# A graph-attention layer and a slice-mixing layer on one core: three reorderings behind the last block

### What is the reference?

```python
x = x + gnn(layernorm(x), adj, W_gcn, W_att, a_att)          # x: 8192 x 128, adj: 8192 x 8192 int32
x = x + ffn(layernorm(x)[None], ...)[0]

def gnn(x, adj, ...):                                          # c = 1
    h = logmap0(expmap0([0, logmap0(x)[:, 1:] @ W_gcn])) @ W_att
    e = h @ a_att[:F] + (h @ a_att[F:]).T
    att = softmax(where(adj > 0, e, MASK_FILL), axis=1)
    emb = proj(elu(att @ h))
    return expmap0(sigmoid(logmap0(emb)))                      # log factor, sigmoid, sinh and cosh of the norm

def ffn(x, ...):                                               # 8 heads of 64, 64 slices
    fx = (x @ W_fx.T + b_fx) per head;  xm = (x @ W_x.T + b_x) per head
    sw = softmax((xm @ W_slice.T + b_slice) / temperature)     # 8192 x (8 x 64) slice weights
    st = (sw.T @ fx) / (sw.sum(0) + 1e-5)                      # 64 tokens of 512, summed over all rows
    ot = hydra(st, ...)                                        # small mixer over the 64 tokens
    return (sw @ ot) @ out_w.T + out_b
```

### Which lines change?

Four moves in the tail, none of which adds or removes an operation. POOL takes the roots of block 15's norm before it prepares the bias weights. ScalarE copies block 14's turned rows behind block 15's squares and two items; its sigmoid of block 15 stands behind four items and no longer six, and three items (before: one) stand between the sigmoid and the exponentials of the norm. TensorE turns two items before block 14's rows. VectorE works block 15's elu before block 14's layer norm, and the log factor before the lower part of block 13's slice weights.

```diff
--- before.py
+++ after.py
@@ -845,8 +845,8 @@
                 deviation(d)
                 keep_factor(d)
                 round_weights(d - 1, 1)
+                norm_roots(e)
                 prepare_bias()
-                norm_roots(e)
                 pool.memset(x1n_late[:, :, 0], 1.0).then_inc(s_x1c, 1)
                 prepare_masks()
                 sigmoid_roots(e)
@@ -1054,7 +1054,6 @@
                         last = act.activation(ex[:, a, 1:D], last_means(h)[:, i, 1:D], ACT.Exp,
                                               scale=c4[:, R_RS, a:a + 1])
                     last.then_inc(s_la, 1)
-                copy_x1nH(d)
                 for h in range(2):
                     act.wait_ge(*((s_y, NSB) if h else (s_ld, LD_ELU)))
                     for a in range(PAIR * h, PAIR * h + PAIR):
@@ -1062,10 +1061,13 @@
                 last.then_inc(s_sy, 1)
                 act.wait_ge(s_sy, NSB)
                 act.activation(c4[:, R_Q1, :], c4[:, R_Q, :], ACT.Copy, bias=1.0).then_inc(s_q1, 1)
-                copies(6)
+                copies(2)
+                copy_x1nH(d)
+                copies(2)
                 sigmoid(e)
+                copies(1)
                 exp_logits(d, 0)
-                copies(1)
+                copies(2)
                 exp_norm(e)
                 exp_logits(d, 1)
                 copies(3)
@@ -1399,8 +1401,8 @@
                         last = mm(last_means(h)[:, i, :], accS[:, a * P:(a + 1) * P], WAe[:, :])
                     last.then_inc(s_lp, 1)
                 split_slices(d - 1, 0)
+                turns(2)
                 turn_x1n(d)
-                turns(2)
                 logits(d, 0, e)
                 turns(2)
                 logits(d, 1, NSB)
@@ -1981,7 +1983,6 @@
                 for h in range(2):
                     dve.wait_ge(s_lp, LP_AGGREGATE[h])
                     dve.reciprocal(c4[:, R_RS, PAIR * h:PAIR * h + PAIR], last_means(h)[:, :, 0]).then_inc(s_ld, 1)
-                b.layernorm()
                 for h in range(2):
                     r = slice(PAIR * h, PAIR * h + PAIR)
                     dve.wait_ge(s_la, LA_EXP[h])
@@ -1991,9 +1992,10 @@
                         last = stt(out=yy[:, k, 1:D], in0=last_means(h)[:, i, 1:D], scalar=c4[:, R_RS, k:k + 1],
                                    in1=ex[:, k, 1:D], op0=ALU.mult, op1=ALU.max)
                     last.then_inc((s_ld, s_y)[h], 1)
+                b.layernorm()
                 b.lower_half()
+                a.log_factor()
                 Second(NSB - 3).lower_weights(1)
-                a.log_factor()
                 b.logits(0)
                 b.logits(1)
                 z.sinh()
```

### Where does the old version spend its time?

One profiled execution on the slowest core, in us unless ns is written; L12 is line 12 of the kernel. 1 busy time (PEld: TensorE's weight loads), 2 busy tenths in 40 slices (PEclk: granted clock), 3 DMA queues, 4 the chain that ended last, 5 costly groups with the idle time before them and its releaser, 6 DMA issues.

```text
span 933.9 us, 18732 instructions
## 1 busy us (share of the span) xinstructions
PE 888.3 (95%) x6013; PEld 714.4 (76%) x6013; DVE 759.1 (81%) x1466; ACT 692.3 (74%) x1157; POOL 280.4 (30%) x209
## 2 busy tenths in 40 slices
PE   6759999999999999999999999999999998789998
PEld 6637677777777777777777777777777776569998
DVE  5989556898989898989898899999998988754334
ACT  4348588979797979797978888888879794633331
POOL 0054013233333333343334242434243435300000
PEclk9869999999999999999999999999999998899999
DMA  6948999999999999999999999999999984126862
GB/s 204 362 188 334 395 357 400 409 395 410 412 410 412 409 413 409 412 410 412 410 412 409 413 410 411 412 411 411 411 412 410 412 300 161 56 95 252 308 207 91
DMA packets 92748, 326.08 MB, mean 349 GB/s; under 512 B 7816, under 2 KB 13320, under 8 KB 88864
## 3 DMA queue, kind: packets, MB, share of 16 engines
q1 hardware_dynamic: 85936, 301.41, 82.5%
q10 hardware_dynamic: 6768, 24.12, 6.4%
HBM read 301.39 MB, written 24.12 MB: 349 GB/s over the span
## 4 chain that ended last, share of the span: by engine, by line
PE 87%; DVE 7%; ACT 3%; issue 1%; DMA 1%; POOL 1%; SPq 0%; DVEq 0%; POOLq 0%; ACTq 0%
PE acc L1155 50%; PE pair L1155 14%; PE tp L1238 12%; PE pST L1155 5%; PE tp L1572 2%; ACT adjT L1002 1%; DVE vst L1614 1%; PE tp L1306 1%; PE tp L1155 1%; DVE xst L1608 1%; DMA xs<-in_x_dram 1%; PE pair L1269 1%; DVE mask L1655 0%; PE tp L1163 0%; ACT yy L930 0%
## 5 line engine op out<-in xcount | busy, mean ns | idle before, releaser
L1002 ACT ACTIVATE adjT<-tp 128x1024 fp32r<-128x1024 uint8 x512 | 493.7, 1035 | 53.2 <-PE acc L1155 46.3
L1155 PE MATMUL acc<-adjT,ghi 128*128 128x512 f32 x1024 | 425.3, 415 | 5.6 <-ACT adjT L1002 3.0
L1155 PE MATMUL acc<-adjT,glo 128*128 128x512 f32 x1024 | 403.3, 394 | 0.0
L1655 DVE TENSOR_SCALAR mask<-adj 128x2048 uint8<-128x2048 int32 x256 | 328.1, 1306 | 14.8 <-PE tp L1238 12.9
L1155 PEld LDWEIGHTS acc<-adjT,ghi 128*128 128x128 f32 x1024 | 193.8, 189 | 41.2 <-issue 3.5
L1155 PEld LDWEIGHTS acc<-adjT,glo 128*128 128x128 f32 x1024 | 194.2, 190 | 33.6
L1238 PEld LDWEIGHTS tp<-identb,mask 128*128 128x128 bf16 x2048 | 117.0, 99 | 71.1 <-issue 58.7
L1238 PE MATMUL tp<-identb,mask 128*128 128x128 bf16 x2048 | 160.7, 222 | 2.1 <-DVE flag L1745 2.1
L757 POOL TENSOR_TENSOR sw<-es,r 128x1024 f32<-128x1024 f32 x29 | 77.2, 2664 | 80.0 <-DVE r L1908 78.7
L717 POOL TENSOR_TENSOR c<-c,expo 128x8 f32<-128x8 f32 x16 | 36.4, 2278 | 118.5 <-ACT yy L930 118.5
L712 POOL TENSOR_TENSOR c<-c,expo 128x8 f32<-128x8 f32 x16 | 29.1, 1816 | 101.8 <-ACT c L920 98.9
(11 more groups left out here) (376 smaller groups left out, 1127.8 us busy)
## 6 DMA issues: line engine op xcount, KB each, us to landing
adj<-in_adj_dram SPq DMA_DIRECT2D x128, 2048.0 KB, 12.0
slice_weights_scratch<-sw ACTq DMA_DIRECT2D x15, 1024.0 KB, 8.0
swl<-slice_weights_scratch SPq DMA_DIRECT2D x9, 1024.0 KB, 7.1
inT<-slice_weights_scratch SPq DMA_DIRECT2D x6, 1024.0 KB, 6.9
xs<-in_x_dram SPq DMA_DIRECT2D x16, 256.0 KB, 6.6
xin<-in_x_dram ACTq DMA_DIRECT2D x16, 256.0 KB, 7.1
x_scratch<-x ACTq DMA_DIRECT2D x16, 256.0 KB, 6.4
out_dram<-lg SPq DMA_DIRECT2D x16, 256.0 KB, 2.6
```

Of the source, the lines that this page charges most:

```text
L1002: act.activation(adjT[:, n % NAT, :], tp8[m % NTP][:, n % GPM, :], ACT.Copy, bias=-FLOOR)\
L1155: return pe.matmul(out_ap, lhsT, rhs, start=start, stop=stop)
L1655: ts(mask[:, h % NMB, :, :], adjb[q % NBUF].rearrange("p (a h j) -> p a h j", a=TA, h=MPQ)[:, :, h % MPQ, :], 0, FLOOR, ALU.is_gt, ALU.add ...
```

### How long did it take before?

| | us |
|---|---|
| median of 3 runs (930.73 to 935.53) | 934.65 |
| the profiled execution's own time | 935.67 |
| its span | 933.9 |
| PE busy | 888.3 (95%) |
| DVE busy | 759.1 (81%) |
| ACT busy | 692.3 (74%) |
| POOL busy | 280.4 (30%) |

### Faster or slower?

The kernel needs nearly the same time, 0.31% less.

| | before | after |
|---|---|---|
| median of 15 runs each | 934.31 us (930.36 to 935.75) | 930.7 us (927.22 to 933.31) |
| ratio | | 0.9969, 95% interval 0.9954 to 0.9984 |
| span of the profiled execution | 933.9 us | 927.9 us |
| TensorE busy | 888.3 us | 887.7 us |

A forecast was written before the change was run, and what follows sets the result against it. TensorE was taken to bound the kernel over the adjacency blocks, with the change acting behind them on block 15's chain. Sigmoid 3.7 us earlier, 1.2 given back: 934.65 - 2.5 = 932.2 us, range 929.4 to 934.8.

The forecast's parts named there:

- the one that counts more: ScalarE's sigmoid of block 15 waits for the fourth turned weight alone, starting at about 791.2, 3.7 us earlier.
- The elu ahead of the layer norm: VectorE: block 14's 2.57 us layer norm leaves the front of block 15's elu, which ends near 782.5 to 783.
- the lower half of block 14: VectorE: now ahead of the log factor, waiting for a layer norm, turn and ScalarE copy; put at 786.2.
- the log factor: VectorE, behind the lower half of block 14: ends near 789.4 instead of 791.73.
- What is given back behind the sigmoid: ScalarE: three copies and a 1.04 us exponential before the exponentials of the norm give back 1.2 of 3.7 us.
- the forecast of the sum: Whole kernel: 3.7 us gained at the sigmoid, 1.2 given back, 2.5 us remain, so 932.2 us.
- a little delay of block 14's logits: TensorE: slight delay, no size given, allowed for in the sigmoid's start at about 791.2.
- The bias weights behind the roots: POOL: the reorder frees nothing, as POOL had waited 2.91 us for ScalarE there.
- The way to slower: TensorE's granted clock falls and stays low through block 15's logits, ending at 936.5 us; chance of slower 0.05.

### Why was the prediction right, and which terms were off?

The kernel took 930.7 us at the median where 934.31 us were measured before, 3.6 us less (the ratio of 0.9969 makes it 2.9 us, between 1.5 and 4.3). Forecast were 932.2 us, 2.5 us less, with a range of 929.4 to 934.8.

**The main cause is that block 15's sigmoid no longer waits on ScalarE behind the copies of two weights that TensorE turns only after block 14's second logits.** Before, it started 3.2 us after its factor was ready. All times here are counted from ScalarE's last copy of the accumulator, where the tail starts. With the whole change but ScalarE's old order, ScalarE waited 3.02 us for the fifth turned weight, the sigmoid started at 16.41 us and the exponentials of block 15's norm at 21.14 us. With ScalarE's order changed too, and the granted clock of TensorE the same up to there, they started at 12.64 and 17.84 us, 3.30 us earlier at the exponentials. From these to the end the tail took 20.96 to 21.11 us in seven of eight traces, so what is gained there is kept. The prediction named this move as the one that counts more, and that held.

**How much it gives depends on TensorE's clock**, which the prediction had only as a danger behind the sigmoid. In the trace of the kernel before, the granted clock was 0.50 for 6.8 us over block 14's logits, and that made the two weights late. With ScalarE's order alone changed, the sigmoid started at 13.98 instead of 17.17 us and the tail fell from 43.01 to 40.01 us; but in that execution the clock stayed at 1.00 there, and the stretch of TensorE's work from block 14's logits to the fifth weight, the same in both kernels, took 5.16 us against 7.72 us. So at most a part of these 3.00 us is the order's. An estimate from these rows is 0.3 us for the order alone at the full clock; its median was 0.9993 of the kernel before.

**The elu ahead of the layer norm** shows no gain by itself, as the sigmoid then still waits for the two weights, and these come no earlier for it: with all but ScalarE's order changed, block 14's logits started 0.31 us later than before. The sigmoid came 0.76 us earlier and the tail was 0.90 us shorter all the same, because the low clock lasted 3.4 us there and not 6.8, which made the same stretch of TensorE's work 1.07 us shorter. Together with ScalarE's new order it counts: of two kernels that both had the full clock up to 17.6 us, the one with the elu moved up as well started the exponentials of the norm at 17.49 us and the other at 19.05 us, 1.56 us later (the first also had idle products on TensorE). The forecast of this part's steps was close: I put the lower half of block 14 at 8.4 us behind the start of the tail, and it ended at 8.41 us. The elu was to end 4.7 to 5.2 us behind it and ended at 5.26 us; the log factor was put at 11.6 us and ended at 11.99 us. Part of what the new order gives comes from an effect I hadn't written down: the layer norm took 2.57 us before, while POOL's cast and bias weights ran (781.20 to 783.25 in the trace, the layer norm 781.02 to 783.59), and 1.10 us after, when POOL was idle. The Trainium skill, page "SBUF — State Buffer", section "SBUF: two separate sides", says that VectorE (in a two-port mode, or with two SBUF inputs against a reading GpSimd operation) and GpSimd take turns on one pair of ports, each for a whole instruction. The traces agree: the same four operations took 2.57 us beside POOL's work and 1.10 us without it. A part of the effect only moved: one operation of the elu took 0.28 us before and 0.82 us after, now beside POOL's cast.

**What is given back behind the sigmoid** was the term that was off. The prediction let the sigmoid start 3.7 us earlier and gave 1.2 us of it back to one exponential and three copies that now stand ahead of the exponentials of the norm. Measured from the start of the tail, the sigmoid came 4.5 us earlier (12.64 against 17.17 us), and the exponentials of the norm 4.06 us earlier (17.84 against 21.90), so 0.5 us were given back. That the forecast of the sum came near the median is in part luck: in the first trace of the changed kernel the exponentials gained 4.06 us and slow logits took 1.76 us of it again, in the second nothing was taken and the tail was 4.20 us shorter than the one trace of the kernel before. From the sigmoid's start to those exponentials I had summed 6.0 us, and they took 5.2: one of the three copies has 144 columns, and two together took 0.77 us, and the first copy's item was ready 0.17 us after the sigmoid. The earlier sigmoid comes from the fourth turned weight: I allowed for a little delay of block 14's logits, and they did start 0.3 us later (8.46 against 8.15 us), but they took less time, because TensorE fell to the lower clock only in their middle. Where its clock was low for 6.8 us, as before, in two variants of the changed kernel, the sigmoid started at 13.40 and 13.42 us, as I had put it (791.2, or 13.4), and the exponentials of the norm 3.0 and 3.2 us earlier than before. So like for like the change is worth about 3 us where I had 2.5, and the term that was mis-sized is what is given back: 0.6 to 0.7 us there, not 1.2.

**The bias weights behind the roots** were said to free nothing. With them ahead of the roots again, POOL was still idle for 0.54 us and started the roots at the same 6.30 us. That held.

**The way to slower**, a clock that stays low through block 15's logits, did happen in the first trace of the changed kernel. The logits took 4.97 us against 3.07 us, and the tail was 1.9 us longer, where I had priced it at 4.3 us (936.5 less 932.2). But it isn't the new order alone that brings it. A second execution of the same kernel had the same times to within 0.1 us up to the exponentials of the norm and then the full clock at the logits, with a tail of 38.81 us. The Trainium skill, page "TensorE: Matmul & The Clock Gate", Part 1, section "What's actually happening", has the gate's measure of activity run freely beside the program, so that the switch falls at another point in another run. These two traces of one kernel agree: the second stretch of low clock, which begins over the turned weights, lasted about 3.4 us in one and 10.2 us in the other. The kernel before and the one with ScalarE's order alone changed agree too: up to block 14's logits their orders are the same, and the clock fell to 0.50 at 7.1 us in one and not at all there in the other.

What stays open is how the 3.6 us of the medians split exactly. The part ahead of the tail varies by more than that between executions (the tail starts between 773.81 and 775.40 us in five traces and between 777.46 and 778.43 us in three, of which two are of variants with the changed order), so the medians of the two halves of the change, 0.9993 and 0.9994 of the kernel before, decide nothing by themselves. Behind the tail, from the copy of the slice sums to the end, the traces take 112.0 to 114.8 us. The split rests on one trace of each kernel, and the clock moved the tail of the changed kernel alone by 1.9 us. TensorE's two items ahead of block 14's rows and the log factor ahead of block 13's slice weights were never taken apart from the elu. The tail of the kernel before was seen once, with its long stretch of low clock at block 14's logits; how often it has that isn't known.

### What carries over to other kernels?

In a tail where one block's chain crosses all engines, look for the instruction of the chain that starts long after its input is ready: here the sigmoid started 3.2 us after its factor, behind copies that waited for TensorE, and moving it ahead of them gave 3.3 us at the same clock, with the rest of the change in place. To make its input ready earlier without that gave nothing, and 1.56 us with it. When a gain is some microseconds of a long kernel, measure the stretch that was changed from its own start in each trace, since the rest of the kernel moves by as much between runs. Before a difference of two traces is put down to the order of instructions, compare TensorE's granted clock over the same work in both: here it made one stretch of the same products 5.16 or 7.72 us long. Whether idle products on TensorE ahead of such a chain pay was not shown: the kernel with the most of them gained 2.6 us on the kernel before, and the change without them 2.9 us.

### What did the runs show of the hardware?

TensorE's granted clock fell to 0.50 in this tail at places and for lengths that differ between executions of the same instructions. Over block 14's logits it was low for 6.8 us in the kernel before and not at all in a kernel whose orders differ from it only further on. In the changed kernel it was low there for about 3.4 us in two traces, and for 6.8 us in a variant that differs from it only behind these logits. Twelve products of 128 x 512 took 3.07 us at 1.00 and 4.97 us mostly at 0.50.

With twenty-nine products of 128 x 256 without use, put in TensorE's two waits of 2.2 and 1.5 us ahead of block 14's logits, and 22 in the gaps of the turned items, the granted clock stayed at 1.00 through the whole tail; the sigmoid then started at 12.01 us instead of 12.6 to 13.4 us, and the tail was 38.49 us. With the late products alone the second fall was missing as well. Each of these two variants has one trace, so chance isn't excluded, and for the first fall it is a near rival, as a kernel without such products was also spared it. But the one filled in both places is the only one of eight traces without a low stretch in the tail, and the two with late products are the only ones without a late fall. The median of the kernel filled in both places, 929.99 us, is 2.6 us under that of the kernel before beside it, about what the change has without fillers.
